# Two-layer transformer decoder with experts: attention results kept on chip for the expert stages, weight splits moved into an earlier attention, rows of two attentions normalised by ScalarE

## What was changed

- The masked cross-attention (L0_xattn) and the pivot attention (L1_xattn) write their normalised rows into a tile that stays on chip for the expert stage that follows. For each batch, some slots later, TensorE transposes the row tile into a free quarter of a PSUM bank, ScalarE copies it out, and TensorE multiplies it with the router into a free part of another bank. The stores of these rows to DRAM and the loads back are gone.
- The high parts of the expert weights are made by ScalarE and the low parts by GpSimd within the attention that loads the weights, in slots 8 to 10 and 12 to 16; in slot 18 GpSimd lays out the masks that spread the router weights, all three copies of them.
- At the start of the expert stage the split of the transposed rows is done by ScalarE (high) and GpSimd (low), behind the exponential of the router.
- In both top-k attentions ScalarE writes the normalised row (scale and shift, the shift made by GpSimd in two more operations) in place of VectorE.
- The expert stage holds token t of a batch in partition t, in place of four neighbouring tokens in one partition, and stores its output by that layout.

```diff
-              scrambled=False, later=None):
+              scrambled=False, later=None, tokens=None):
...
                             sp.dma_start(q_st[32 * a:32 * a + 32, stack.par].bitcast(F32), rows[qn]).then_inc(stacked[stack.par], 16)
-                    if done.within(NB):
+                    if tokens is None and done.within(NB):
                         wait(sp, x_ready, done, 1, 1)
                         sp.dma_start(out[done.index], x_new[:, done.par, :]).then_inc(stored[done.par], 16)
...
+                    if later is not None and t.off in (12, 14, 16):
+                        later.split_low(pool, (t.off - 12) // 2)
+                    if later is not None and t.off == 18:
+                        later.lay_spread(pool)
...
                                 .then_inc(rstd_ready, 1)
+                            if topk:
+                                pool.tensor_scalar(mean_neg[:], mv[:, 0:1], -1.0, None, ALU.mult)\
+                                    .then_inc(rstd_ready, 1)
+                                wait(pool, rstd_ready, b, 2, 2)
+                                pool.tensor_tensor(shift[:], mean_neg[:], rstd[:], ALU.mult).then_inc(shift_ready, 1)
...
+                        if tokens is not None and b.plus(-3).within(NB):
+                            tokens.route(pe, b.plus(-3))
...
+                        if tokens is not None and q == 0 and t.plus(-4).within(NB):
+                            pe.wait_ge(v_ready, min(ahead.off, NB))
+                            tokens.turn(pe, t.plus(-4), x_ready)
...
+                if tokens is not None:
+                    tokens.turn(pe, Batch(NB - 1), x_ready)
+                    for n in (3, 2, 1):
+                        tokens.route(pe, Batch(NB - n))
...
+                        if tokens is not None and q == 0 and t.plus(-4).within(NB):
+                            if ahead.within(NB):
+                                wait(act, tr_done, ahead, 1, 1)
+                            tokens.copy(act, t.plus(-4))
...
+                        if later is not None and q == 2 and t.off in (8, 9, 10):
+                            later.split_high(act, t.off - 8)
+                        if topk and q == 3 and prev2.within(NB):
+                            wait_par(act, stored, prev2.plus(-2), 16)
+                            wait(act, shift_ready, prev2, 1, 1)
+                            act.activation(x_new[:, prev2.par, :], Y[:, 0:P], ACT.Identity, bias=shift[:],
+                                           scale=rstd[:]).then_inc(x_ready, 1)
...
-                    elif q == 3 and b.within(NB):
-                        apply(b)
...
 
-                    wait_par(dve, stored, b.plus(-2), 16)
+                    if tokens is None:
+                        wait_par(dve, stored, b.plus(-2), 16)
                     wait(dve, rstd_ready, b, 1, 1)
-                    dve.tensor_scalar(x_new[:, b.par, :], Y[:, 0:P] if add_on_pe else x_sum[:], mv[:, 0:1],
+                    row = x_new[:, b.par, :] if tokens is None else tokens.x_all[:, b.off, :]
+                    dve.tensor_scalar(row, Y[:, 0:P] if add_on_pe else x_sum[:], mv[:, 0:1],
                                       rstd[:, 0:1], ALU.subtract, ALU.mult).then_inc(x_ready, 1)
 
...
 
-def pivot_attention(nc, name, c, x, kv, out, wq, bq, wk, bk, wv, bv, wo, bo, *, topk):
...
+                        tokens.load(sp)
...
-                    done = t.plus(-3)
-                    if done.within(NB):
-                        wait(sp, x_ready, done, 1, 1)
-                        sp.dma_start(out[done.index], x_new[:, done.par, :]).then_inc(stored[done.par], 16)
...
+                    pool.tensor_scalar(mean_neg[:], mv[:, 0:1], -1.0, None, ALU.mult).then_inc(rstd_ready, 1)
+                    wait(pool, rstd_ready, b, 2, 2)
+                    pool.tensor_tensor(shift[:], mean_neg[:], rstd[:], ALU.mult).then_inc(shift_ready, 1)
...
+                    if b.plus(-2).within(NB):
+                        tokens.route(pe, b.plus(-2))
...
+                        if q == 3 and prev3.within(NB):
+                            pe.wait_ge(v_ready, min(ahead2.off, NB))
+                            tokens.turn(pe, prev3, x_ready)
...
+                def apply(b):
+                    wait(act, shift_ready, b, 1, 1)
+                    act.activation(tokens.x_all[:, b.off, :], Y[:, 0:P], ACT.Identity, bias=shift[:], scale=rstd[:])\
+                        .then_inc(x_ready, 1)
...
+                        if q == 3 and prev3.within(NB):
+                            if ahead2.within(NB):
+                                wait(act, tr_done, ahead2, 1, 1)
+                            tokens.copy(act, prev3)
...
+                        if q == 0 and prev3.within(NB):
+                            apply(prev3)
...
-                def apply(b):
-                    wait_par(dve, stored, b.plus(-2), 16)
-                    wait(dve, rstd_ready, b, 1, 1)
-                    dve.tensor_scalar(x_new[:, b.par, :], Y[:, 0:P], mv[:, 0:1], rstd[:, 0:1],
-                                      ALU.subtract, ALU.mult).then_inc(x_ready, 1)
...
-                    if q == 0 and prev3.within(NB):
-                        apply(prev3)
...
+    def split_high(self, act, n):
+        whole, high, _ = self.halves[n]
+        act.wait_ge(self.loaded, 48)
+        act.activation(high[:], whole, ACT.Copy).then_inc(self.hi_ready, 1)
+
+    def split_low(self, pool, n):
+        whole, high, low = self.halves[n]
+        pool.wait_ge(self.hi_ready, n + 1)
+        pool.tensor_tensor(low[:], whole, high[:].bitcast(F32), ALU.subtract).then_inc(self.lo_ready, 1)
+
+    def lay_spread(self, pool):
+        pool.memset(self.spread[:], 0.0).then_inc(self.spread_set, 1)
+        pool.wait_ge(self.spread_set, 1)
+        for n in range(ROUTE_PARTS):
+            rows = self.spread[32 * n:32 * n + self.E]
+            pool.memset(rows, 1.0).then_inc(self.spread_set, 1)
+            pool.wait_ge(self.spread_set, 3 * n + 2)
+            pool.affine_select(out=rows, in_=rows, compare_op=ALU.is_ge, fill=0.0, base=0,
+                               pattern=[[P, self.NW], [1, P]], channel_multiplier=-self.span)\
+                .then_inc(self.spread_set, 1)
+            pool.wait_ge(self.spread_set, 3 * n + 3)
+            pool.affine_select(out=rows, in_=rows, compare_op=ALU.is_ge, fill=0.0, base=self.span - 1,
+                               pattern=[[-P, self.NW], [-1, P]], channel_multiplier=self.span)\
+                .then_inc(self.spread_set, 1)
+        pool.wait_ge(self.spread_set, 3 * ROUTE_PARTS + 1)
...
+        self.bank = c.banks[4][:, 3 * P:4 * P]
+        self.scores = c.banks[7][:, 2 * P:2 * P + NB * E]
...
+    def turn(self, pe, b, x_ready):
+        wait(pe, x_ready, b, 1, 1)
+        wait(pe, self.copied, b.plus(-1), 1, 1)
+        pe.transpose(self.bank, self.x_all[:, b.off, :], self.c.ident[:]).then_inc(self.turned, 1)
+
+    def copy(self, act, b):
+        wait(act, self.turned, b, 1, 1)
+        act.activation(self.xT[:, b.off, :], self.bank, ACT.Copy).then_inc(self.copied, 1)
+
+    def route(self, pe, b):
+        if b.off == 0:
+            pe.wait_ge(self.router_in, 16)
+        wait(pe, self.copied, b, 1, 1)
+        pe.matmul(self.scores[:, self.E * b.off:self.E * b.off + self.E], self.xT[:, b.off, :], self.w_router[:],
+                  start=True, stop=True).then_inc(self.routed, 1)
...
+def experts(nc, name, c, tokens, out, weights, *, renormalise):
...
-        def by_fours(tokens):
-
-            return tokens.rearrange("b t d -> (b t) d").rearrange("(p s) d -> p s d", s=TB)
...
-            xT_all = rsb("xT_all", [P, NT, TW])
+            xT_all = tokens.xT[:].rearrange("p (u s) t -> p u (s t)", s=TB)
...
-                @block.sync
-                def _(sp):
-                    with nc.allow_non_contiguous_dma("4 KB, once"):
-                        sp.dma_start(w_router[:].unsqueeze(2), router.unsqueeze(2)).then_inc(router_in, 16)
-                    for u in range(NT):
-                        sp.dma_start(x_all[:, TB * u:TB * u + TB, :],
-                                     by_fours(x[TB * u:TB * u + TB])).then_inc(x_in[u], 16)
-
...
-                    pool.memset(spread[:], 0.0).then_inc(base_set, 1)
                     pool.memset(part[:], 0.0).then_inc(base_set, 1)
                     pool.iota(order[:], pattern=[[-1, E]], base=E, channel_multiplier=0,
                               allow_small_or_imprecise_dtypes=True).then_inc(base_set, 1)
-                    pool.wait_ge(base_set, 3)
-                    first = spread[0:E]
-                    pool.memset(first, 1.0).then_inc(base_set, 1)
-                    pool.wait_ge(base_set, 4)
-
-                    pool.affine_select(out=first, in_=first, compare_op=ALU.is_ge, fill=0.0,
-                                       base=0, pattern=[[P, NW], [1, P]], channel_multiplier=-SPAN).then_inc(base_set, 1)
```

(112 more changed lines are left out.)

26 lines of the change are left out of this document (12 added, 14 removed).

## The computation

```python
x = layernorm(x + L0_attn(x))            # 16 heads of 8, relative bias, top 32 scores of each row, head gates
x = layernorm(x + L0_xattn(ctx, x, ctx)) # causal and masked
x = layernorm(x + L0_ffn(x))             # 8 experts, F = 256, best 2 by router, silu(x@gate) * (x@up) @ down
x = layernorm(x + L1_attn(x))            # causal
x = layernorm(x + L1_xattn(x, ctx))      # top 64 scores of each row
x = layernorm(x + L1_ffn(x))             # 8 experts, F = 176, best 2
# router of an expert stage: probs = softmax(x @ w_router); the two largest weigh the experts' outputs
```

## Where the time went without the edit

| what | value |
|---|---|
| median of three runs | 2924.02 us (2917.21 to 2924.4) |
| profiled execution: its own time, its span | 2923.34 us, 2921.6 us |
| mean granted TensorE clock | 0.861 |
| busy share of the span | VectorE 84%, TensorE matmuls 75%, GpSimd 70%, ScalarE 59% |

### One profiled run, no edit

One profiled execution on the slowest core, in us unless ns is written; L12 is line 12 of the kernel. 1 busy time (PEld: TensorE's weight loads), 2 busy tenths in 40 slices (PEclk: granted clock), 3 DMA queues, 4 the chain that ended last, 5 costly groups with the idle time before them and its releaser, 6 DMA issues. The chain is left out here.

```text
span 2921.6 us, 75130 instructions
## 1 busy us (share of the span) xinstructions
PE 2178.6 (75%) x24633; PEld 1413.8 (48%) x24633; DVE 2456.8 (84%) x10974; ACT 1735.8 (59%) x5608; POOL 2031.5 (70%) x2516
## 2 busy tenths in 40 slices
PE   5766676676666999699987997677776667744998
PEld 2333333333324666577764665345554444423776
DVE  7999999999994998667765887699999999895676
ACT  3444444444434888355545886688888888852444
POOL 5767767776764777455555776599889999864555
PEclk8778777778777999699997999788889998875999
DMA  2000000000002333100004332011111111101000
GB/s 68 7 9 8 9 7 9 8 9 7 9 6 77 116 116 108 34 4 8 8 12 120 109 108 77 16 20 21 21 21 22 21 21 21 20 10 37 4 12 15
DMA packets 223372, 97.68 MB, mean 33 GB/s; under 512 B 89618, under 2 KB 210084, under 8 KB 222884
## 3 DMA queue, kind: packets, MB, share of 16 engines
q1 hardware_dynamic: 222884, 92.06, 11.4%
HBM read 60.51 MB, written 31.47 MB: 31 GB/s over the span
## 5 line engine op out<-in xcount | busy, mean ns | idle before, releaser
L509 POOL TENSOR_SCALAR L_attn_keep<-L_attn_s,L_attn_top 128x128 f32<-128x128 f32 x512 | 299.8, 603 | 227.3 <-DVE L_attn_top L926 227.3
L2131 POOL TENSOR_TENSOR L_ffn_hid_lo<-L_ffn_hid,L_ffn_hid_hi 128x512 fp32r<-128x512 f32 x216 | 278.8, 1291 | 239.9 <-ACT L_ffn_hid_hi L2208 239.7
L1346 POOL TENSOR_SCALAR L_xattn_keep<-L_xattn_s,L_xattn_cut 128x128 f32<-128x128 f32 x512 | 345.6, 691 | 78.6 <-DVEq L1665 78.3
L926 DVE MAX8 L_attn_top<-L_attn_work 128x8 f32<-128x128 f32 x1536 | 340.7, 302 | 0.0
L665 PE MATMUL bank<-ident,L_attn_p 128*128 128x128 f32 x1024 | 180.6, 305 | 207.1 <-POOL L_attn_p L513 207.1
L665 PEld LDWEIGHTS bank<-ident,L_attn_p 128*128 128x128 f32 x1024 | 134.3, 155 | 352.5 <-POOL L_attn_p L513 341.8
L935 DVE MATCH_REPLACE8 L_attn_work<-L_attn_top,L_attn_work 128x128 f32<-128x128 f32 x1024 | 276.6, 300 | 0.0
L2268 DVE TENSOR_TENSOR L_ffn_prod<-L_ffn_silu,bank 128x512 f32<-128x512 f32 x216 | 148.3, 687 | 147.0 <-PE bank L2146 134.4
L2218 ACT ACTIVATE L_ffn_silu<-bank 128x512 f32<-128x512 f32 x216 | 129.1, 598 | 233.1 <-PE bank L2146 231.1
L819 ACT ACTIVATE L_attn_s<-bank 128x512 f32<-128x512 f32 x128 | 76.4, 597 | 268.7 <-PE bank L650 268.7
L1435 PE MATMUL bank<-L_xattn_k_bd,L_xattn_q 128*128 128x512 f32 x256 | 154.0, 686 | 63.1 <-POOL L_xattn_k_bd L1363 33.9
(11 more groups left out here) (325 smaller groups left out, 7550.0 us busy)
## 6 DMA issues: line engine op xcount, KB each, us to landing
L_xattn_parts<-L_xattn_split SPq DMA_DIRECT2D x32, 256.0 KB, 2.2
L_attn_parts<-L_attn_split SPq DMA_DIRECT2D x32, 256.0 KB, 2.0
L_xattn_k_st<-L_xattn_parts SPq DMA_DIRECT2D x96, 64.0 KB, 1.9
L_xattn_q_st<-L_xattn_parts SPq DMA_DIRECT2D x96, 64.0 KB, 2.0
L_attn_k_st<-L_attn_parts SPq DMA_DIRECT2D x96, 64.0 KB, 1.9
L_attn_q_st<-L_attn_parts SPq DMA_DIRECT2D x96, 64.0 KB, 2.0
x_after<-L_attn_x_new SPq DMA_DIRECT2D x64, 64.0 KB, 1.5
L_xattn_x_tok<-x_after SPq DMA_DIRECT2D x64, 64.0 KB, 1.9
```

The costliest lines, as they stand in the source:

```text
L509: op = pool.tensor_scalar(keep[:, h, :], s_sb[:, j, h, :], least, None, ALU.is_ge)
L926: op = dve.max(top8[:, j, h, r, :], src[:, j, h, :])
L1346: op = pool.tensor_scalar(keep[:, h, :], s_sb[:, b.par, j, h, :], cut[:, j, h:h + 1], None, ALU.is_ge)
L2131: pool.tensor_tensor(hid_lo[:, n % 2, :], hid[:, n % 2, :], hid_hi[:, n % 2, :].bitcast(F32), ALU.subtract).then_inc(hid_lo_ready, 1)
```

## A guess before measuring

One chain through every engine bounds the attention-to-expert boundaries; in-order engines, VectorE busiest in the first, pace the attentions. Terms -36 - 11 - 5 + 8 + 13 + 5 = -26 give 2898 us, range 2874 to 2917.

## Timing with the edit

New time over old: 1.0017, so close to no change.

The kernel after took 2926.82 us (median), the kernel before 2921.43 us beside it: a ratio of 1.0017, with a 95% interval of 1.0011 to 1.0024. It is 0.2% slower, where 2898 us had been forecast.

The account below looks back on a forecast made before the run.

Parts of the forecast that it names:

- The boundaries: Between an attention and its experts: reload, 32 transposes, weight splits and 64 router passes leave; 19 and 17 us, 36 gained.
- The list of what leaves and what stays: At the boundaries: reload, transposes, splits, router passes leave; cast and chain stay; last transpose, copy, router product replace the store wait.
- the cast ahead of the chain: At the first boundary: VectorE starts at 1186.2 with the identity cast, 3.6 us beside GpSimd's memsets.
- the router chain: At the first boundary, behind the identity cast: the chain stays at 18.2 us, so the boundary ends near 1208.
- Normalising on ScalarE: Row normalising leaves VectorE: 32 x 0.35 us, 11 us gained in the first attention; 5 counted in the pivot attention.
- GpSimd's work in the first attention: Low halves and spread masks, some 35 us, much of it fitting idle time (587 of 830 us busy); 8 us charged.
- In the causal attention 13 were charged for GpSimd: Low halves and spread masks, some 35 us of GpSimd work, at 9 us per batch with short slack; 13 us charged.
- The on-chip rows in the masked cross-attention: Transposes and copies added in the masked cross-attention: cost perhaps 5 us.
- The strongest way to the other side: ScalarE and TensorE additions lengthen both cross-attentions' batches by 0.7 us: 45 us return, VectorE gain lost, about 2948; slower 0.07.

## Afterwards

### Why the prediction was wrong

The forecast was 2898 us, 26 less, and the kernel got 5 us slower. The main cause of the outcome: the weight preparation moved into the first and the causal attention lengthens them by 35 us, while it takes only 14 off the two boundaries between an attention and the first expert product. By the distances from batch to batch (slots), which add up to 36, the ten mask operations of each attention cost 21.4 together, as they hold up GpSimd's own work, the three low parts of each 9.5 together, as GpSimd's subtractions hold up VectorE, and ScalarE's high parts 5.2, in the causal attention alone. With the preparation alone put back at the boundaries, and all else as in the change, the kernel took 2901.6 us, 0.7% less than before; the two attentions got 14.3 and 20.9 us shorter, and the boundaries 8.4 and 5.9 longer.

Point by point:

- **The boundaries: 36 us were to go (19 and 17), 26.5 went (14.6 and 11.9).** The list of what leaves and what stays was right: reload, transposes, router passes and splits were gone, and the last transpose, copy and router product took as long as the last store; the cast ahead of the chain took 2.70 us beside one memset, not 3.6. The step that failed is that the router chain, VectorE's search for the two best experts with what follows it up to the first gate matmul, "stays" at its 18.2 us; it took 23.9. Eight of its operations, those with two inputs in the on-chip memory, rose from 0.42 to between 0.92 and 1.37 us, 5.7 us in all at each boundary, because the change put GpSimd's eight subtractions beside it that had stood ahead of it. With these subtractions done by VectorE behind the chain the operations took 0.42 us again and the kernel took 2916.1 us, 0.4% less than after the change. The Trainium skill, page "SBUF — State Buffer", section "SBUF: two separate sides", says that "The shared pair is an exclusive lock, not a bandwidth split": of a VectorE operation with two inputs there and a GpSimd operation that reads there, the one that starts first holds the pair for the whole instruction, and the other waits. The trace agrees in kind, 0.92 to 1.37 us for two inputs and 0.42 for the one-input reductions in between.
- **Normalising on ScalarE: 11 us in the first attention, right.** Its slots went from 26.70 to 26.36 us; with the weight preparation out of the way the stage was 10.6 us shorter than before. In the pivot attention 5 us were counted; its time was 766.4 us before, and 757.4 to 764.9 in the kernel after and four variants of it. That spread is as large as the effect, so its size stays open.
- **GpSimd's work in the first attention: 8 charged, 14.3 measured.** In the causal attention 13 were charged for GpSimd and 20.9 measured in all, of which 5.2 are ScalarE's (next point) and about 15.7 GpSimd's: three times 1.29 for the subtractions and 12.7 for the masks make 16.6 by the slots. The work itself was overrated (35 us each; in fact three subtractions of 4.51 us and 10.3 us of masks in the one, three of 3.17 and 13.6 in the other). What failed is the charge by the busy share of the stage: it says whether the work fits into GpSimd's idle time as a whole, and neither where the work stands in GpSimd's order nor what it does to VectorE. Two things came in its place.
  - The masks act by the order. In the causal attention GpSimd is idle for 2.0 us per slot, in one place, where it waits for ScalarE's split. Ten mask operations in a row, 14.2 us, put there let TensorE wait 9.73 us for its key blocks and cost 12.7, of which 2.6 fall into the next slot, where TensorE's granted clock was 0.50 after that wait. In the first attention they cost 8.7. The same ten operations, one per slot, left each of the ten slots at its normal length, and the kernel took 2904.9 us, 0.8% less than with them in a row.
  - The low parts act through VectorE. In each of the six slots one VectorE operation that reads and writes the on-chip memory, 0.34 us in the causal attention and at most 0.37 in the first, lasted 2.85 and 2.04 us and ended with GpSimd's subtraction. In the causal attention TensorE and ScalarE waited for VectorE behind it, and no engine for GpSimd; in the first VectorE had no gap that could take it up. The slots got 1.29 and 1.87 us longer, 9.5 in all. This is read from the order in time; no run moved the low parts alone.
- **ScalarE's high parts in the causal attention: put at nothing, 5.2 measured.** They are three copies of 1.39 us, in slots that got 1.27, 1.94 and 2.02 longer. Each copy stands between the exponentials and the output copy that TensorE waits for, and TensorE's wait there rose from 0.65 to 1.91 us each time; the other 1.4 us lie in the second and third of these slots, where the granted clock was 0.50 from 1635.4 to 1638.8. ScalarE's order in the trace:

```profile
1623.35 1.14 ACT L826 ACTIVATE L_attn_p<-bank,L_attn_neg_max 128x128 f32<-128x128 f32 x4 [0.40 <-DVE L_attn_neg_max L1145]
1624.36 1.39 ACT L1861 ACTIVATE L_moe_gate_hi<-L_moe_w_gate 128x1408 fp32r<-128x1408 f32 x1
1625.63 0.61 ACT L913 ACTIVATE L_attn_o_raw<-bank 128x512 f32<-128x512 f32 x1
```

- **The on-chip rows in the masked cross-attention: 5 charged, 6.9 measured** (from VectorE's first reciprocal there to the first cast 263.4 us in place of 256.5, some 0.2 us per batch). The strongest way to the other side, 0.7 us more per batch in both cross-attentions, did not come.
- **The last expert loop: not foreseen, +2.4.** From its first product to the end it is 2.4 to 2.7 us longer in the kernel after and four variants of it, all with on-chip rows; after the change it takes 26.0 us per four batches against 25.7, both at a granted clock of 1.00, while the loop of the first layer went from 36.4 to 36.0. The reason was not sought.

The sum of the forecast thus lacked 9.5 us at the boundaries, 14.2 in the first and the causal attention, and some 8 in small terms, the cross-attention, the last loop and the pivot attention among them: from -26 to +5.8 us in the two profiled executions.

### What to carry to other kernels

Work moved off a boundary into a pipelined stage is priced at the place where it enters, not by the idle share of its engine. First compare it with the engine's idle gap at that place: here 14.2 us of masks at a gap of 2.0 cost 12.7, and the same work cut into pieces that fit the gap, one per slot, cost nothing. Then look at what runs beside it on the other engines: here a subtraction on GpSimd held one short VectorE operation until it ended, in the attentions as at the boundary, where subtractions that had stood ahead of the router chain raised its two-input operations from 0.42 us to between 0.92 and 1.37 when they came to lie beside it. Read the slot length batch by batch before and after; here it named each moved operation with its price. The rows of all engines within the slot then show what that price is paid for.

### What the runs showed of the hardware that was not expected

- A VectorE operation can be held back over several GpSimd instructions. With the masks back at the boundary and GpSimd's eight subtractions issued without a pause behind them, one operation of 0.42 us took 10.52 us and ended with the last of them (9.79 us for the eight); the sentence of the Trainium skill cited above speaks of one instruction. In the kernel after, where GpSimd had waited for ScalarE's first high part, the chain got in between the same eight subtractions, at 0.92 to 1.37 us an operation. What decides between the two was not tried.
- In this kernel it is not only operations with two inputs that are held. A VectorE operation with one tile and a constant as its inputs (128x4) took 2.04 us beside GpSimd's subtraction in place of at most 0.37, and one VectorE operation took 1.01 us in place of 0.34 beside a GpSimd memset, whose row names no input. Beside the same subtraction four of VectorE's MAX8 together kept their 0.86 us, and a MATCH_REPLACE8 its 0.28. The identity cast that opens an expert stage fits this: it took 2.70 us, from 1196.63 on, beside a memset of 2.66 from 1196.59 on, and 3.59 in the kernel before, beside two memsets.
- GpSimd's mask operations on 8 partitions took as long as on 96: memsets of 0.94 and 0.95 us. A select took 1.09 us in the attention; the 3.0 us read before the change was a select beside VectorE's subtractions.
- TensorE's granted clock at the start of the first expert loop differed between kernels that did the same 3.65 us of transposes shortly before it. In the kernel after it was 0.50 of full speed (1.2 GHz), with the low parts on VectorE 1.00 (2.4 GHz). The idle time before those transposes, 22.5 us and 16.9 us, does not explain it: with the masks back at the boundary it was 27.7 us, and the first gate matmul ran at 1.00 too (0.47 us against 0.77). The cause stays open. The windows of the first two kernels, the kernel after first (bounds, us, busy us of PE, PEld, DVE, ACT, POOL, granted clock, DMA share, GB/s):

```profile
1223.20:1228.00 4.80, 4.75 (x11) 3.49 (x12) 1.38 (x2) 1.96 (x3) 0.00 (x0) 0.50 0.01 3
```

```profile
1216.00:1221.00 5.00, 4.90 (x20) 3.42 (x20) 2.92 (x5) 3.85 (x6) 0.92 (x1) 1.00 0.01 3
```
